# Nine looked-up tables in a pair's first half, sample-pair features, three transpose banks and a plain fp32 first layer in a DLRM tower

### What does this kernel compute?

```python
e = jnp.stack([tbl_0[ids[:, 0]], ..., tbl_25[ids[:, 25]]], axis=1)
combined = jnp.concatenate([dense[:, None, :], e], axis=1)          # 2048 x 27 x 128
interactions = jnp.einsum('bnd,bmd->bnm', combined, combined)
z = jnp.concatenate([dense, interactions[:, TRIU_I, TRIU_J]], axis=1)
h = jnp.concatenate([z, dense], axis=1)                             # 607 columns
h = jnp.maximum(h @ W_top1 + b_top1, 0.0)                           # 512
h = jnp.maximum(h @ W_top2 + b_top2, 0.0)                           # 256
y = h @ W_top3
```

### What was edited?

Table 14 (feature 15) is looked up by one-hot products too, nine tables in all, and is no longer gathered: a tile has 17 gathers instead of 18. All nine lookups stand in the first half of a pair, for both of its tiles; before, four of them served tile 1 of a pair and tile 0 of the next. featT holds two samples side by side for each feature, and a move of looked-up features covers both tiles. ps_t has three banks instead of two. The first layer's weights and inputs are no longer split into two fp32r parts: 16 plain fp32 products a pair stand for 48 fp32r ones, z is loaded from DRAM straight into the place where it is used, and the second layer of a pair runs one pair later instead of two. ScalarE issues half of the stores of each second tile. TensorE multiplies identities 18 times at the start. Most removed lines of the functions above are left out here.

```diff
-    A, BB = (4, 6, 11, 13), (16, 17, 18, 19)
-    LOOK = A + BB
+    LOOK = (4, 6, 11, 13, 16, 17, 18, 19, 15)
     NL, HALF = len(LOOK), 2
-    NA = len(A)
-    GROUPS = ((0, 1, 2, 3), (7, 8, 9, 10), (5, 12, 14, 15), (20, 21, 22, 23), (24, 25, 26))
-    NG, GROUP = len(GROUPS), len(GROUPS[0])
+    GROUPS = ((0, 1, 2, 3), (7, 8, 9, 10), (5, 12, 14), (20, 21, 22, 23), (24, 25, 26))
+    NG = len(GROUPS)
+    SLOT = [sum(len(g) for g in GROUPS[:k]) for k in range(NG + 1)]
...
-    USES = (("T", 0, 0), ("A", 0), ("T", 0, 1), ("T", 0, 2), ("T", 0, 3), ("A", 1), ("T", 0, 4),
-            ("T", 1, 0), ("B", 0), ("T", 1, 1), ("T", 1, 2), ("T", 1, 3), ("B", 1), ("T", 1, 4))
-    LAST_USES = USES[:11] + (("B", 1), ("T", 1, 3), ("T", 1, 4))
-    PRO = 2
-    STEADY = len(USES)
-    assert PRO % 2 == 0 and STEADY % 2 == 0
-    def last_pair(i):
-        return isinstance(i, int) and i == PAIRS - 1
+    USES = (("A", 0), ("T", 0, 0), ("A", 1), ("T", 0, 1), ("A", 2), ("T", 0, 2), ("A", 3), ("T", 0, 3), ("A", 4),
+            ("T", 0, 4), ("T", 1, 0), ("T", 1, 1), ("T", 1, 2), ("T", 1, 3), ("T", 1, 4))
+    BANKS, STEADY = 3, len(USES)
+    assert STEADY % BANKS == 0
...
-        w1_h = sb("w1_h", [P, ZC + 1, H1])
-        w1_l = sb("w1_l", [P, ZC + 1, H1])
+        w1 = sb("w1", [P, ZC + 1, H1])
+        w1_dense2 = sb("w1_dense2", [P, H1])
...
+        featT = sb("featT", [D, 2, P // HALVES, N, HALVES])
+        feat_all = featT[:].rearrange("p b q f j -> p (b q) f j")
+        gout = sb("gout", [P, HALVES, N, GS])
+        z = sb("z", [P, ZC + 1, 2 * P])
...
-        ps_t = pb("ps_t", [P, 2, BANK])
-        ps_g = pb("ps_g", [P, 2, 2, BANK])
+        ps_t = pb("ps_t", [P, BANKS, BANK])
+        ps_g = pb("ps_g", [P, 2, BANK])
         ps_m = pb("ps_m", [P, BANK])
-        ps_id = pb("ps_id", [P, 2, 2 * P])
+        ps_id = pb("ps_id", [P, 2, 2, 2 * P])
...
+        STEPS = ((0, 1), (2,), (3,), (4, 5), (6, 7), (8,))
+        STEP = [s for s, xs in enumerate(STEPS) for _ in xs]
...
+        def looked_moves(bank, xs):
+            return [(feat_all[:, :, f0:end:step, :].rearrange("p q f j -> p f q j"),
+                     ps_t[:, bank, a * 2 * P:(a + n) * 2 * P].rearrange("p (f q j) -> p f q j", f=n, j=HALVES))
                     for a, f0, end, step, n in runs([LOOK[x] for x in xs])]
...
-            def split_pairs(i, b=None):
-                dve.wait_ge(s_zp_h, i + 1 + (b or 0))
-                cols = columns(b)
-                nc.vector.tensor_tensor(z_l[0:ZP, 0:ZC, cols].bitcast(fp32r), z_raw[:, :, cols], z_h[0:ZP, 0:ZC, cols],
-                                        ALU.subtract).then_inc(s_zp_l, 1)
-            def split_dense(i):
-                dve.wait_ge(s_zd_h, i + 1)
-                for b in range(2):
-                    last = nc.vector.tensor_tensor(dense_part(z_l, b).bitcast(fp32r), dense_of(b), dense_part(z_h, b),
-                                                   ALU.subtract)
-                last.then_inc(s_zd_l, 1)
             def sum_weights():
                 dve.wait_ge(s_w1, 48)
-                nc.vector.tensor_tensor(w_raw[:, ZC, :], w_raw[:, ZC, :], w_raw[:, ZC + 1, :], ALU.add).then_inc(s_wsum, 1)
-            def split_weights():
-                dve.wait_ge(s_w1_h, 2)
-                nc.vector.tensor_tensor(w1_l[0:ZP, 0:ZC, :].bitcast(fp32r), w_raw[0:ZP, 0:ZC, :],
-                                        w1_h[0:ZP, 0:ZC, :], ALU.subtract)
-                nc.vector.tensor_tensor(w1_l[:, ZC, :].bitcast(fp32r), w_raw[:, ZC, :], w1_h[:, ZC, :],
-                                        ALU.subtract).then_inc(s_w1_l, 1)
-            for x in range(NA, NL):
-                one_hots(x, -1)
-                table_rest(x)
-            for x in (0, 1):
+                nc.vector.tensor_tensor(w1[:, ZC, :], w1[:, ZC, :], w1_dense2[:], ALU.add).then_inc(s_wsum, 1)
...
+            for x in range(NL):
                 one_hots(x, 0)
                 table_rest(x)
             def pair(i):
...
+                if not (static(i) and i == 0):
+                    for x in range(RING // HALF, NL):
+                        one_hots(x, i)
                 for u in (0, 2):
                     gram(i, 0, u)
...
+                if static(i) and i == 0:
                     sum_weights()
...
                 if not final(i):
...
+                    for x in range(RING // HALF):
                         one_hots(x, i + 1)
...
+                for u in (0, 2):
+                    gram(i, 1, u)
...
+                act.wait_ge(s_gram_v, 4 * i + 4)
+                act.wait_ge(s_gram_a, 4 * i + 4)
...
+                if x == STEPS[STEP[x]][-1]:
+                    following = step_after_next(STEP[x], i)
+                    if not (static(following[1]) and following[1] == PAIRS):
+                        spread_ids(*following)
...
-                            lanes = featT[:, b, LANES * g0 + j:LANES * g0 + j + HALVES, :]
+                            lanes = featT[:, b, LANES // HALVES * g0 + j // HALVES].rearrange("p f j -> p (f j)")
...
+            def layer1(i, h):
+                if h == 0:
                     if static(i) and i == 0:
...
+                        pe.wait_ge(s_w1, 48)
+                        pe.wait_ge(s_wsum, 1)
                         pe.wait_ge(s_w2, 64)
...
+                    pe.wait_ge(s_zd, i + 1)
+                    for b in range(2):
+                        pe.wait_ge(s_zld[b], 64 * (i + 1))
+                    if from_pair(i, 1):
                         pe.wait_ge(s_y, i)
...
+                else:
+                    pe.wait_ge(s_h1, 2 * i + 1)
+                for c in range(HC1 // 2 * h, HC1 // 2 * (h + 1)):
+                    for zz in reversed(range(ZC + 1)):
+                        rows = P if zz == ZC else ZP
+                        last = nc.tensor.matmul(out1(c), w1[0:rows, zz, c * P:(c + 1) * P], z[0:rows, zz, :],
+                                                start=(zz == ZC), stop=(zz == 0))
+                last.then_inc(s_p1, 1)
...
+            keep_busy(8)
+            pe.wait_ge(s_ids16, NL)
+            for s in range(2):
+                spread_ids(s, 0)
+            keep_busy(10)
+            pe.wait_ge(s_blank, 1)
             def pair(i):
...
+                lookups(0, i)
                 if from_pair(i, 2):
                     layer3(i - 2)
...
+                transposes(0, 0, i)
+                lookups(1, i)
+                transposes(0, 1, i)
+                lookups(2, i)
+                transposes(0, 2, i)
+                lookups(3, i)
                 if from_pair(i, 1):
                     layer1(i - 1, 0)
...
+                transposes(0, 3, i)
+                lookups(4, i)
+                transposes(0, 4, i)
                 if from_pair(i, 1):
                     layer1(i - 1, 1)
...
+                gram(i, 0)
+                for k in range(3):
+                    transposes(1, k, i)
+                if from_pair(i, 1):
+                    layer2(i - 1, 0)
+                for k in range(3, NG):
+                    transposes(1, k, i)
+                if from_pair(i, 1):
+                    layer2(i - 1, 1)
                 gram(i, 1)
...
+            def last_layer1_tile0():
+                pe.wait_ge(s_zd, PAIRS)
+                pe.wait_ge(s_zld[0], 64 * PAIRS)
+                for c in range(HC1):
+                    for zz in reversed(range(ZC + 1)):
+                        rows = P if zz == ZC else ZP
+                        last = nc.tensor.matmul(out1(c, 0), w1[0:rows, zz, c * P:(c + 1) * P],
+                                                z[0:rows, zz, columns(0)], start=(zz == ZC), stop=(zz == 0))
+                last.then_inc(s_last1, 1)
...
             all_pairs(pe, pair)
-            for c2 in range(HC2):
-                layer2(PAIRS - 2, c2)
-            for c in range(HC1):
-                layer1(PAIRS - 1, c, 0)
             layer3(PAIRS - 2)
+            last_layer1_tile0()
             pe.wait_ge(s_gram_v, 2 * TILES)
             pe.wait_ge(s_gram_a, 2 * TILES)
-            for c2 in range(HC2):
-                layer2(PAIRS - 1, c2, 0)
-            last_layer1()
+            last_layer2(0)
+            last_layer1_tile1()
+            last_layer3(0)
             pe.wait_ge(s_y, PAIRS - 1)
-            layer3(PAIRS - 1, 0)
-            last_layer2()
-            layer3(PAIRS - 1, 1)
+            last_layer2(1)
+            last_layer3(1)
```

More of the change, by code:

```diff
@@ L119, in dlrm_tower_kernel @@
         b2_sb = sb("b2_sb", [P, HC2])
-        early = sb("early", [P, (ZC + 2) * H1])
-        w_raw = early[:].rearrange("p (z h) -> p z h", z=ZC + 2)
+        early = sb("early", [P, sum(LC[x] * D for x in IN_EARLY)])
         h1 = early[:, 0:HC1 * 2 * P].rearrange("p (c s) -> p c s", c=HC1)
@@ L216, in half_before, with numbers_bank, step_after_next, spread_number @@
         def half_before(x, i, e):
[L218 to L233, removed]
+            n = half(x, i, e) - RING
```

(249 more changed lines are left out.)

252 lines of the change are left out of this document (76 added, 176 removed).

### Where does the old version spend its time?

How to read it: one execution, slowest core, us unless ns; L and a number is a source line. 1 busy time by engine, 2 the same in 40 slices (tenths; PEclk the granted TensorE clock), 3 DMA queues, 4 the chain that set the end, 5 groups by cost and what they waited for, 6 DMA issues and landing times.

```text
span 403.6 us, 10594 instructions
## 1 busy us (share of the span) xinstructions
PE 347.0 (86%) x4244; PEld 328.5 (81%) x4244; DVE 200.3 (50%) x218; ACT 187.6 (46%) x292; POOL 279.7 (69%) x296
## 2 busy tenths in 40 slices
PE   1978888888969898797989799997989798899797
PEld 1977777788959898696979698897979697799696
DVE  5757696655435655461555546462455455240200
ACT  3254454445544545353545435553546455353342
POOL 6778777777777777777777777777777777774000
PEclk9999999899999999998999989998999999899899
DMA  7956253433342424242252524242242424242030
GB/s 210 267 140 189 57 111 71 98 79 86 73 101 63 101 63 89 78 89 71 59 107 63 107 63 89 78 89 72 59 106 63 103 60 92 68 91 58 7 52 1
DMA packets 70856, 35.55 MB, mean 88 GB/s; under 512 B 56549, under 2 KB 64853, under 8 KB 70834
## 3 DMA queue, kind: packets, MB, share of 16 engines
q1 hardware_dynamic: 60142, 16.15, 19.0%
q0 software_dynamic: 9216, 18.89, 18.2%
q10 hardware_dynamic: 1476, 0.19, 0.4%
HBM read 29.22 MB, written 5.98 MB: 87 GB/s over the span
## 4 chain that ended last, share of the span: by engine, by line
POOL 62%; issue 22%; PE 13%; ACT 1%; DMA 1%; POOLq 0%
POOL emb L403 62%; PE ps_t L711 3%; PE ps_g L745 2%; PE ps_m L772 1%; PE ps_m L784 1%; PE ps_t L772 1%; PE ps_m L793 1%; PE ps_t L731 1%; PE ps_g L849 1%; PE ps_t L849 1%; DMA emb<-in_tbl_dram,idx 1%; PE ps_g L784 0%; ACT featT L534 0%; DMA idx<-in_ids_dram 0%; PE ps_g L860 0%
## 5 line engine op out<-in xcount | busy, mean ns | idle before, releaser
L403 POOL DMA_INDIRECT emb<-in_tbl_dram,idx x288 | 278.8, 968 | 89.1 <-issue 87.5
L437 DVE TENSOR_TENSOR onehot<-ps_id,row 125x1024 fp32r<-125x1024 f32 (+3 forms) x136 | 153.6, 1187 | 102.9 <-PE ps_id L694 98.9
L711 PE MATMUL ps_t<-onehot,tab_h 125*128 125x256 f32 (+1 forms) x562 | 155.0, 310 | 6.6 <-DVE tab_l L448 5.5
L711 PE MATMUL ps_t<-onehot,tab_l 125*128 125x256 f32 (+1 forms) x562 | 148.8, 299 | 0.0
L711 PEld LDWEIGHTS ps_t<-onehot,tab_h 125*128 125x128 f32 x562 | 117.8, 210 | 8.0 <-issue 6.1
L711 PEld LDWEIGHTS ps_t<-onehot,tab_l 125*128 125x128 f32 x562 | 117.9, 210 | 0.0
L534 ACT COPY featT<-ps_t 128x512 f32<-128x512 f32 (+1 forms) x96 | 91.5, 1014 | 37.5 <-PE ps_t L731 36.5
L542 ACT COPY featT<-ps_t 128x256 f32<-128x256 f32 x64 | 38.4, 711 | 112.6 <-PE ps_t L711 112.6
L731 PE MATMUL ps_t<-ident,emb 128*128 128x128 f32 x304 | 49.5, 285 | 33.5 <-DMA emb<-in_tbl_dram,idx 27.1
L731 PEld LDWEIGHTS ps_t<-ident,emb 128*128 128x128 f32 x304 | 34.8, 145 | 41.0 <-issue 27.4
L745 PEld LDWEIGHTS ps_g<-featT 128*54 128x54 f32 x2048 | 55.1, 132 | 13.2 <-ACT featT L534 9.3
(11 more groups left out here) (65 smaller groups left out, 171.7 us busy)
## 6 DMA issues: line engine op xcount, KB each, us to landing
gram_dram<-gout SPq DMA_DIRECT2D x62, 91.1 KB
emb<-in_tbl_dram,idx POOLq DMA_INDIRECT x288, 2.5
z_raw<-gram_dram SPq DMA_DIRECT2D x32, 58.5 KB
gout<-in_tbl_dram SPq DMA_DIRECT2D x3, 448.0 KB
emb<-in_r_dense_features_dram SPq DMA_DIRECT2D x16, 64.0 KB, 1.9
featT<-in_tbl_dram SPq DMA_DIRECT2D x2, 448.0 KB
early<-in_tbl_dram SPq DMA_DIRECT2D x2, 448.0 KB
z_raw<-gram_dram SPq DMA_DIRECT2D x16, 52.0 KB
```

The source lines that it names most:

```text
L403: pool.indirect_dma_start(emb[:, b, k, x, :], None, tables[n - 1][:, :], bass.IndirectOffsetOnAxis(ap=idx[:, b, n - 1:n], axis=0),).then_i ...
L437: nc.vector.tensor_tensor(onehot[:, buffer(x, e), 0:c, 0:w].bitcast(fp32r), numbers, mine, ALU.is_equal).then_inc(s_onehot, 1)
L711: last = nc.tensor.matmul(out, part[:, FIRST[x] + e * c + k, :].bitcast(fp32r), onehot[:, buffer(x, e), k, 0:width(x, i)].bitcast(fp32r), ...
```

### How fast was the old version?

| | before |
|---|---|
| time, median of 3 (lowest to highest) | 405.11 us (402.96 to 405.61) |
| the profiled execution: time, span on the core | 405.45 us, 403.6 us |
| TensorE matmul busy | 347.0 us (86%) |
| TensorE weight load busy | 328.5 us (81%) |
| VectorE busy | 200.3 us (50%) |
| ScalarE busy | 187.6 us (46%) |
| GpSimd busy | 279.7 us (69%) |
| mean granted TensorE clock | 0.969 of full |
| the chain of work that ended last | GpSimd 62%, issue 22%, TensorE 13% |

### Did it help?

Run time went down by 6.1%.

The changed kernel takes 380.16 us (median of 4, 379.49 to 380.9), a ratio of 0.9389 to the kernel before (405.36 us, median of 4; 95% interval of the ratio 0.9354 to 0.9424), 6.1% faster. The profiled execution has a span of 377.7 us, 25.9 us less than before, and a mean granted TensorE clock of 0.986 instead of 0.969.

A forecast was written before the change was run, and what follows sets the result against it. The kernel was taken as bound by GpSimd's gathers, TensorE close behind and leading after the change. Pair 0's end at 55 us, seven pairs of 44.7 us and 17 us of tail gave 385 us, range 374 to 398.

The forecast's parts named there:

- 16 gathers less on GpSimd: On GpSimd, 16 gathers fewer over the whole kernel were to save 20 us.
- The tail: Behind the last Gram matrix: layer 2 done earlier and no split products, an estimated 6 us less, 17 us left.
- TensorE catching up: In each pair, TensorE takes the lead over GpSimd with about 3 us more work, at 44 to 45.5 us.
- The added work: On TensorE, per pair: 2.2 us for the ninth table, 1.2 us for fp32 layer 1, less 0.3 us for two transposes.
- the base of 42 us: TensorE's work per pair before the change, put at some 42 us.
- the clock would rise: On TensorE, fewer waits for gathers were to keep the granted clock up; no time was given for it.
- The start: Pair 0 was to end near 55 us, still about at the pace of its gathers.
- VectorE's part: At the start, nine tables pass VectorE, each with two one-hots of 1.19 us and a subtraction: 33 us.
- The way to a slower end: Lookups at VectorE's 2.4 us a table, ScalarE's moves holding the second half: 48.5 us a pair, 412 us; slower 0.05.
- The prediction's 43.5 us for GpSimd: GpSimd's time per pair after the change: 34 gathers at 1.28 us each, issue included.

### Why was the prediction right?

The prediction was 385 us in a range of 374 to 398 with 0.88 on faster; measured were 380.16 us, 6.1% faster than before.

**The main cause: 16 gathers less on GpSimd, whose chain of gathers set the end.** The prediction took 20 us for them. The last gather ended 20.0 us earlier in the changed kernel (349.6 instead of 369.6 us). With the gather of table 14 (one a tile) put back into the changed kernel, into a slot that nobody reads, the time was 399.7 us instead of 380.16 us; with it taken from the kernel before and nothing else changed, the time was 386.4 us, against 404.08 us for the kernel before on the same chip. So the gathers are worth 17.7 to 19.5 us, from either side. All the other changes together are worth 4.4 us beside 18 gathers a tile (404.08 to 399.7 us) and some 6 us beside 17 (386.4 to 380.16 us); no run takes the third bank, the order of the work, the products without splits and the products of identities at the start apart.

**The tail: shorter, as predicted, but by less where the prediction looked.** The prediction took 6 us off the stretch behind the last Gram matrix and left 17 us of it. There it was 4.2 us: 22.8 us before and 18.6 us after. From the last gather to the end it is 34.0 us before and 28.1 us after, 5.9 us less; that this comes so near to the 6 us is luck, as 1.7 us of it stand ahead of the matrix's end, a stretch that the prediction counted with the pairs. The parts: 0.5 us to the start of the last Gram matrix (6.4 us before, 5.9 us after), 1.2 us in its products (4.78 us before, when TensorE came from a wait of 2.9 us for ScalarE's move and had a granted clock of 0.71, 3.6 us after, at 1.00), and 4.2 us behind them (22.8 us before, 18.6 us after), where layer 2 of the pair before had taken 3.65 us. The changed kernel with the gather put back keeps this gain alone: 28.0 us behind its last gather, and a time 1.2% under that of before. How much of the 4.2 us is layer 2 done ahead and how much the missing splits wasn't tried in a run of its own.

**TensorE catching up, right, but with a lead of almost nothing.** The prediction added some 3 us a pair for the ninth table and the fp32 layer to 42 us of work, and had TensorE at 44 to 45.5 us a pair. Measured were 42.5 us: the seven pairs from 61.4 us to 359.06 us. This term was mis-sized by some 2 us a pair. The added work held: at the full clock TensorE was busy for 39.0 us of a pair before and for 42.0 us after, 3.0 us more, and layer 1 took 1.73 us for each of its four parts. What failed was the base of 42 us, 3 us too high. It is about what 46 us a pair less the waits for gathers (27.1 us in all) come to. But a pair of before took 44.9 us, and in four of five steady pairs TensorE was busy for 40.3 to 40.7 us, of which some 1.5 us came from the lower clock. This is the timeline of TensorE before, at a wait for a gather:

```profile
231.83 0.90 PE L731 MATMUL ps_t<-ident,emb 128*128 128x128 f32 x4 [2.67 <-DMA emb<-in_tbl_dram,idx]
232.38 0.56 PE L711 MATMUL ps_t<-onehot,tab_h 125*128 125x256 f32 x1
232.74 0.41 PE L711 MATMUL ps_t<-onehot,tab_l 125*128 125x256 f32 x1
232.95 0.41 PE L711 MATMUL ps_t<-onehot,tab_h 125*128 125x256 f32 x1
...
235.57 0.28 PE L711 MATMUL ps_t<-onehot,tab_h 125*128 125x256 f32 x1
235.69 0.28 PE L711 MATMUL ps_t<-onehot,tab_l 125*128 125x256 f32 x1
```

And two windows of the same stretch (the window and its length, the busy us of the five engines, then granted clock, DMA share, GB/s):

```profile
232.40:235.20 2.80, 2.80 (x17) 2.71 (x15) 0.00 (x0) 1.17 (x1) 2.04 (x3) 0.50 0.19 47
235.60:237.60 2.00, 2.00 (x20) 2.00 (x19) 1.97 (x2) 0.00 (x0) 1.63 (x2) 1.00 0.33 80
```

Behind an idle time of 2.67 us the lookups start 0.21 us apart at a granted clock of 0.50, from 235.57 us on 0.12 us apart at 1.00: the lower and the upper of the clock's two levels (1.2 and 2.4 GHz). The granted clock of such a pair was 0.96. Once gathers come in time, the clock stays at 1.00, and TensorE's busy time rises by 1.3 to 1.7 us only, to 42.0 us a pair. That the waits cost this busy time is shown by the gather put back into the changed kernel: with TensorE's work unchanged its clock fell from 0.986 to 0.966 in the mean, and its busy time rose from 348.8 to 357.0 us. The prediction said that the clock would rise and took no time for it.

**The start, too early by 6 us.** The prediction had pair 0 end near 55 us; it ended at 61.4 us. VectorE's part was right: nine tables took from 6.5 to 38.8 us, 32 us. But the transposes of pair 0's tile 1 then waited 3.2 and 2.4 us for gathers. Nine gathers in pair 0 had taken 1.39 to 1.85 us instead of 0.94 us, 6.8 us more in sum, which is enough for both waits; no run without them was made. Behind the waits the second Gram matrix ran at a granted clock of 0.54, 5.76 us instead of 3.55 us. In sum 61.4 + 297.7 (seven pairs) + 18.6 = 377.7 us, where the prediction had 55 + 312.9 + 17 = 385 us: the start and the tail came out 8 us longer, the pairs 15 us shorter, so the total is nearer than its terms.

**The way to a slower end did not come.** It was that nine lookups in the first half would run at VectorE's pace and ScalarE's moves would hold the second half. With one sample behind the other in featT, as before, ScalarE's moves to it took 128.4 us instead of 68.2 us, and the time stayed (380.17 us). VectorE was busy 24 us of a pair of 42.8 us and had three tables ready before the pair began.

**Where it stands now.** GpSimd and TensorE are level: 34 gathers of 0.94 us with 0.30 to 0.31 us of issue make some 42.4 us a pair, and TensorE took 42.5 us. The prediction's 43.5 us for GpSimd came from the mean of 968 ns, which has some longer gathers in it. With one more gather a tile taken out of the changed kernel the time was 378.84 us, no measurable gain, and GpSimd then waited 12.7 us for TensorE.

### What carries over to other kernels?

Where one engine issues without a break from start to end, count its items: what takes one away is worth nearly its whole time (here 17.7 to 19.5 us for 20 us of gathers), up to the point at which the next engine is level; then the same cut is worth nothing. Before adding work to the second engine, read its busy time at the clock that was granted: part of it may be time at the lower level, caused by the very waits that the change takes away. Split the time at the last item of the bounding engine and account for the part ahead of it and the part behind it apart.

### What did the runs show of the hardware that was not expected?

A gather on GpSimd is held by VectorE. In the changed kernel the gathers last 0.94 us, but nine of those of pair 0 last 1.39 us and more, and each starts while VectorE subtracts two SBUF operands (tab_l) or adds two (the weights). GpSimd's timeline, and then VectorE's:

```profile
11.12 0.95 POOL L397 DMA_INDIRECT emb<-in_tbl_dram,idx  x1 [0.30 <-issue]
12.37 1.82 POOL L397 DMA_INDIRECT emb<-in_tbl_dram,idx  x1 [0.30 <-issue]
14.50 0.95 POOL L397 DMA_INDIRECT emb<-in_tbl_dram,idx  x1 [0.30 <-issue]
15.75 1.84 POOL L397 DMA_INDIRECT emb<-in_tbl_dram,idx  x1 [0.30 <-issue]
```

```profile
12.16 1.22 DVE L439 TENSOR_TENSOR tab_l<-w,tab_h 125x1024 fp32r<-125x1024 f32 x1
15.55 1.22 DVE L439 TENSOR_TENSOR tab_l<-z,tab_h 125x1024 fp32r<-125x1024 f32 x1
```

The gather that starts at 12.37 us, inside the subtraction that ends at 13.38 us, ends 0.88 us late; the one at 14.50 us takes 0.95 us. Eight of the nine end 0.90 to 0.91 us after VectorE's next instruction has started (behind the ninth it has none): they take their usual time once the subtraction is over. A gather that already runs when a subtraction starts is not longer (8.62 us: 0.94 us, with a subtraction from 8.76 us on). One-hots, with one operand in PSUM, run between the subtractions and hold no gather. The nine cost 6.8 us together. In the kernel before the subtraction of z's second part held one gather in each of seven pairs in the same way (1.07 to 1.67 us, 2.4 us more in sum), which the plain fp32 layer takes away. The Trainium skill says so in "SBUF — State Buffer", section "Who interferes with whom": a VectorE instruction with two SBUF inputs contends with a GpSimd instruction that reads SBUF. By that rule the gathers, which read their ids in SBUF, are held and the one-hots hold none; the trace agrees, with 1.82 to 1.85 us against 0.94 us. No run of its own tested it.

A move's time on ScalarE goes by how its output lies. With one sample behind the other 128x512 elements went to featT one by one (4 bytes, 108 bytes apart) in 1192 to 1225 ns, and in the changed kernel two by two (8 bytes, 216 bytes apart) in 629 to 636 ns. The moves of gathered features of that size, first the changed kernel, then the one with the old layout:

```profile
L483 ACT COPY featT<-ps_t 128x512 f32<-128x512 f32 x48 | 29.7, 636 | 15.3 <-PE ps_t L661 14.4
```

```profile
L483 ACT COPY featT<-ps_t 128x512 f32<-128x512 f32 x48 | 56.9, 1225 | 2.2 <-PE ps_t L661 1.8
```

The Trainium skill has in "SBUF — State Buffer", section "Door 1: The DMA port swizzle (why `[64,N]` ≈ `[32,N]`)", that SBUF works in lines of 16 bytes and that two accesses to a line are needed for full bandwidth; the trace's factor of 1.9 agrees with that. In this kernel it was worth nothing, as the moves were hidden.
